# Norms of a power iteration on 21 partitions with one scan for the scales, and attention maxima of all quads copied by head

### Which function is being tuned?

```python
# 1: causal attention, 16 heads of 8, low-rank keys and values
c_kv = x @ W_DKV; k = c_kv @ W_UK; v = c_kv @ W_UV; q = x @ W_UQ
probs = softmax(where(causal, q k^T / sqrt(8), -inf)); x = layernorm(x + (probs v) @ W_O)
# 2: low-rank MLP with GELU
x = layernorm(x + gelu(x @ U1 @ V1 + b1) @ U2 @ V2 + b2)
# 3: linear recurrence with spectrally normalised A, B, C
for W in (A, B, C):
    u = ones / sqrt(128)
    for _ in range(10):
        v = W.T @ u; v = v / (norm(v) + 1e-12)
        u = W @ v;   u = u / (norm(u) + 1e-12)
    v = W.T @ u; v = v / (norm(v) + 1e-12)
    W = W / (u @ (W @ v))
h_t = h_{t-1} @ A.T + x_t @ B.T; x = layernorm(x + h_t @ C.T)
# 4: gated MLP with integer weights scaled by 1/127
x = layernorm(x + (silu(x @ wg.T) * (x @ wu.T)) @ wd.T)
```

### What was edited?

The squared norms are formed on 21 partitions and 3 columns; the roots are taken in that shape, and norms and squares are then transposed to 3 partitions by a new step, `spectral(8)`. One scan on VectorE makes all 21 scales in place of a chain of 20 steps and a first one on GpSimd. Quad 2 joins `DIRECT`: its maxima are transposed head by head (16 transposes, not 8), and copied by ScalarE for heads 0 and 1 and by VectorE for heads 2 and 3, with no transfer. The orders of the engines are new throughout.

```diff
-DIRECT = (0, 1, 3)
+DIRECT = (0, 1, 2, 3)
-WARM_START, WARM_ROWS = 5, 6
+WARM_START, WARM_ROWS = 5, 9
-        halves = sb("halves", [3, NORMS])
+        halves = sb("halves", [NORMS, 3])
-        nsq = sb("nsq", [3, NORMS])
-        nrm = sb("nrm", [3, NORMS])
+        nsq = sb("nsq", [NORMS, 3])
+        nrm = sb("nrm", [NORMS, 3])
 GpSimd:
-            nc.gpsimd.memset(pick[:, :, :], 0.0).then_inc(s_const, 1)
-            pool.wait_ge(s_const, 6)
-            for i in range(3):
-                nc.gpsimd.memset(pick[:, i, i:i + 1], 1.0).then_inc(s_const, 1)
...
-            def scale(k):
-                before = ones[0:3, 0:1] if k == 0 else scales[:, k - 1:k]
-                nc.gpsimd.tensor_scalar(scales[:, k:k + 1], before, eps_scaled[:, :], nrm[:, k:k + 1],
-                                        ALU.mult, ALU.add)._wait_ge(s_po, k + 3).then_inc(s_po, 1)
...
-            mask(0, 0); mask(0, 1); mask(0, 3); mask(0, 2); even_products(); odd_products(); mask(1, 0); roots()
-            mask(1, 1); scale(0); scale(1); scale(2); scale(3); scale(4); scale(5); scale(6); mask(1, 3); mask(1, 2)
-            scale(7); scale(8); scale(9); scale(10); mask(2, 0); mask(2, 1); scale(11); mask(2, 3); mask(2, 2)
-            scale(12); scale(13); scale(14); scale(15); scale(16); scale(17); scale(18); scale(19); scale(20)
-            sigma(0); sigma(1); sigma(2); root(0, 0); root(0, 1); root(0, 2); root(0, 3); root(1, 0); root(1, 1)
...
+            even_products(); odd_products(); mask(0, 0); mask(0, 1); mask(0, 3); mask(0, 2); roots(); sigma(0)
+            sigma(1); sigma(2); mask(1, 0); mask(1, 1); mask(1, 3); mask(1, 2); mask(2, 0); mask(2, 1); mask(2, 3)
+            mask(2, 2); root(0, 0); root(0, 1); root(0, 2); root(0, 3); root(1, 0); root(1, 1); root(1, 2); root(1, 3)
 ScalarE:
-            exp(8); exp(9); copy_spectral(4); dequant(1); dequant(2); copy_max(1, 0); copy_max(1, 1); exp(10); exp(11)
-            exp(12); copy_max(1, 2); copy_max(1, 3); exp(13); exp(14); copy_spectral(5); exp(15); exp(16); exp(17)
-            copy_spectral(6); exp(18); exp(19); copy_half(2, 0); copy_ctx(0); copy_half(2, 1); exp(20); exp(21)
+            copy_max(0, 2); copy_max(0, 3); exp(5); exp(6); exp(7); exp(8); exp(9); copy_spectral(6); dequant(2)
+            copy_max(1, 1); copy_max(1, 0); copy_max(1, 2); exp(10); copy_max(1, 3); exp(11); exp(12); exp(13)
+            exp(14); exp(15); exp(16); copy_max(2, 0); copy_max(2, 1); exp(17); exp(18); exp(19); exp(20); exp(21)
 VectorE:
             def sigma_recip():
-                v.reciprocal(sig[:, 1:2], nsq[:, NORMS - 1:NORMS])._wait_ge(s_mr, misc_freed("spectral", 6)).then_inc(s_sig, 1)
+                v.reciprocal(sig[:, 1:2], misc[0:3, 2 * NORMS - 1:2 * NORMS])._wait_ge(s_mf, misc_filled("spectral", 8)).then_inc(s_sig, 1)
+                v.tensor_tensor_scan(scales[:, :], eps_scaled[:, 0:1].to_broadcast([3, NORMS]), misc[0:3, 0:NORMS], 1.0,
+                                     ALU.mult, ALU.add)._wait_ge(s_po, 2).then_inc(s_mr, 1)
...
-            reduce(24); negate(2, 0); reduce(25); reduce(26); sigma_recip(); negate_low(2, 0); reduce(27); reduce(28)
-            reduce(29); negate(2, 1); negate_low(2, 1); reduce(30); reduce(31); reduce(32); reduce(33); reduce(34)
-            negate(3, 0); negate_low(3, 0); reduce(35); reduce(36); reduce(37); reduce(38); ctx_recip(0); reduce(39)
-            negate(3, 1); negate_low(3, 1); copy_ctx(1); ctx_norm(0); mask_last(0, 0); copy_max(3, 2); copy_max(3, 3)
-            mask_last(1, 0); copy_ctx(2); ctx_recip(1); mask_last(3, 0); ctx_norm(1); mask_last(0, 1); mask_last(2, 0)
-            mask_last(1, 1); mask_last(3, 1); ctx_recip(2); ctx_norm(2); copy_last_ctx(0); copy_last_ctx(1)
+            reduce(24); negate(2, 0); sigma_recip(); negate_low(2, 0); reduce(25); reduce(26); reduce(27); reduce(28)
+            reduce(29); negate(2, 1); reduce(30); negate_low(2, 1); reduce(31); copy_max(2, 2); reduce(32)
+            copy_max(2, 3); reduce(33); reduce(34); negate(3, 0); negate_low(3, 0); reduce(35); reduce(36); reduce(37)
+            reduce(38); reduce(39); negate(3, 1); copy_ctx(1); negate_low(3, 1); ctx_recip(0); mask_last(0, 0)
+            ctx_norm(0); mask_last(1, 0); mask_last(3, 0); copy_max(3, 3); copy_max(3, 2); mask_last(2, 0)
+            ctx_recip(1); copy_ctx(2); mask_last(0, 1); ctx_norm(1); mask_last(3, 1); mask_last(1, 1); ctx_recip(2)
 TensorE:
                 elif i == 6:
                     pe.wait_ge(s_mo, 2)
-                    pe.wait_ge(s_const, 9)
                     for m in range(3):
-                        last = mm(misc[0:3, 0:NORMS], pick[:, m, :], moments_sb[:, m, :], start=(m == 0), stop=(m == 2))
+                        last = mm(misc[0:NORMS, m:m + 1], moments_sb[:, m, :], ones[:, 0:1], start=True, stop=True)
                     last.then_inc(s_mf, 1)
+                elif i == 8:
+                    tr(misc[0:3, 0:NORMS], nrm[:, :], ident[0:NORMS, 0:NORMS])._wait_ge(s_po, 3)
+                    tr(misc[0:3, NORMS:2 * NORMS], nsq[:, :], ident[0:NORMS, 0:NORMS]).then_inc(s_mf, 1)
...
-            s2(26); s2(27); ctx_t(0); s2(28); s1(39); s2(29); pv(1, 3); pv(1, 2); s2(30); s2(31); s2(32)
-            warm_scores(0); pv(2, 0); pv(2, 1); max_t(3, 1); pv(2, 3); pv(2, 2); s2(33); s2(34); s2(35); ctx_t(1)
-            s2(36); warm_scores(1); s2(37); warm_scores(2); warm_scores(3); warm_scores(4); s2(38); s2(39); ctx_t(2)
-            pv(3, 0); pv(3, 3); pv(3, 1); pv(3, 2); warm_scores(5); residual(0, 0); residual(0, 1); spectral(7)
+            pv(1, 1); max_t(3, 0); s1(37); s2(29); s1(38); s1(39); pv(1, 3); pv(1, 2); s2(30); s2(31); ctx_t(0)
+            residual(0, 0); residual(0, 1); s2(32); s2(33); s2(34); pv(2, 0); max_t(3, 1); pv(2, 1); pv(2, 3)
+            pv(2, 2); s2(35); ctx_t(1); s2(36); s2(37); s2(38); warm_scores(0); warm_scores(1); s2(39); warm_scores(2)
+            warm_scores(3); ctx_t(2); pv(3, 0); pv(3, 1); pv(3, 3); pv(3, 2); spectral(7); warm_scores(4)
```

More of the change, by code:

```diff
@@ L83 @@
 PV_ORDER = (0, 1, 3, 2)
-WARM_START, WARM_ROWS = 5, 6
[L88 to L92, removed]
+WARM_START, WARM_ROWS = 5, 9
+MISC = [("spectral", 1), ("spectral", 2), ("spectral", 3), ("spectral", 4), ("spectral", 5), ("max_t", 0, 0),
+        ("max_t", 0, 1), ("spectral", 6), ("max_t", 1, 0), ("max_t", 1, 1), ("spectral", 8), ("max_t", 2, 0),
+        ("max_t", 2, 1), ("max_t", 3, 0), ("ctx_t", 0), ("max_t", 3, 1), ("ctx_t", 1), ("ctx_t", 2),
+        ("spectral", 7), ("power", 0), ("power", 1), ("power", 2), ("power", 3), ("power", 4), ("power", 5),
+        ("power", 6), ("power", 7)]
 def misc_filled(*what):
@@ L123, in exps_of_block @@
     return NT * n + 1 + max(p for p, t in enumerate(S2_ORDER[n]) if any(b == j and h in heads for b, h in TILES[t]))
-LAST_MASKS = [(0, 0), (1, 0), (3, 0), (0, 1), (2, 0), (1, 1), (3, 1)]
+LAST_MASKS = [(0, 0), (1, 0), (3, 0), (2, 0), (0, 1), (3, 1), (1, 1)]
 def last_masked(j):
@@ L176, in build_program @@
         causalT = sb("causalT", [P, P], BF16)
-        pick = sb("pick", [P, 3, 3])
         minus_half = sb("minus_half", [P, 1])
-        halves = sb("halves", [3, NORMS])
+        halves = sb("halves", [NORMS, 3])
         warm = sb("warm", [P, P], BF16)
@@ L485, in _ @@
             pool.wait_ge(s_se, 2)
-            nc.gpsimd.tensor_tensor(root_gain[:, :], gain[:, :], halves[:, 0:1], ALU.pow)._wait_ge(s_const, 11).then_inc(s_po, 1)
+            nc.gpsimd.tensor_tensor(root_gain[:, :], gain[:, :], halves[0:3, 0:1], ALU.pow)._wait_ge(s_const, 7).then_inc(s_po, 1)
             nc.gpsimd.tensor_scalar(eps_scaled[:, :], root_gain[:, :], EPS_NORM, None, ALU.mult)._wait_ge(s_po, 1).then_inc(s_po, 1)
@@ L511, in sigma @@
                     nc.gpsimd.tensor_tensor(sig[:, 0:1], scales[:, NORMS - 2:NORMS - 1], scales[:, NORMS - 1:NORMS],
-                                            ALU.mult)._wait_ge(s_po, NORMS + 3).then_inc(s_sig, 1)
+                                            ALU.mult)._wait_ge(s_mr, misc_freed("spectral", 8)).then_inc(s_sig, 1)
                 elif step == 1:
@@ L528, in root @@
                                         ALU.pow)._wait_ge(s_aggr[stage], i + 1).then_inc(s_root[stage], 1)
-            mask(0, 0); mask(0, 1); mask(0, 3); mask(0, 2); even_products(); odd_products(); mask(1, 0); roots()
-            mask(1, 1); scale(0); scale(1); scale(2); scale(3); scale(4); scale(5); scale(6); mask(1, 3); mask(1, 2)
-            scale(7); scale(8); scale(9); scale(10); mask(2, 0); mask(2, 1); scale(11); mask(2, 3); mask(2, 2)
-            scale(12); scale(13); scale(14); scale(15); scale(16); scale(17); scale(18); scale(19); scale(20)
-            sigma(0); sigma(1); sigma(2); root(0, 0); root(0, 1); root(0, 2); root(0, 3); root(1, 0); root(1, 1)
-            root(1, 2); root(1, 3); root(2, 0); root(2, 1); root(2, 2); root(2, 3); root(3, 0); root(3, 1); root(3, 2)
-            root(3, 3)
```

(95 more changed lines are left out.)

2 lines of the change are left out of this document (removed).

### What does the profiler show before the change?

How to read it: one execution, slowest core, us unless ns; L and a number is a source line. 1 busy time by engine, 2 the same in 40 slices (tenths; PEclk the granted TensorE clock), 3 DMA queues, 4 the chain that set the end, 5 groups by cost and what they waited for, 6 DMA issues and landing times.

```text
span 100.6 us, 2290 instructions; the slowest of 8 cores (98.7 to 100.6 us)
## 1 busy us (share of the span) xinstructions
PE 90.5 (90%) x719; PEld 61.5 (61%) x725; DVE 72.2 (72%) x277; ACT 53.0 (53%) x126; POOL 43.3 (43%) x92
## 2 busy tenths in 40 slices
PE   4899999869999899999679999999999999899950
PEld 1246674534563664445235558797769888799940
DVE  3738707999999989998935943953365898955761
ACT  2325250239998997499805949357996100134300
POOL 6950399860072049988987100800232000441240
PEclk9999999999999999999999999999999999999997
DMA  2910154722222210021000000000000000000001
GB/s 7 275 57 0 30 113 107 260 58 53 50 47 55 52 46 13 2 60 21 7 0 0 3 7 0 0 0 0 0 7 0 0 0 0 0 7 0 26 26 55
DMA packets 3751, 3.63 MB, mean 36 GB/s; under 512 B 948, under 2 KB 3164, under 8 KB 3740
## 3 DMA queue, kind: packets, MB, share of 16 engines
q1 hardware_dynamic: 3020, 1.98, 8.4%
q10 hardware_dynamic: 592, 1.38, 4.6%
q0 software_dynamic: 128, 0.13, 0.6%
HBM read 1.64 MB, written 0.26 MB: 19 GB/s over the span
## 4 chain that ended last, share of the span: by engine, by line
PE 65%; DVE 15%; DMA 5%; ACT 4%; another core or an unknown queue 4%; issue 3%; POOLq 1%; POOL 1%; ACTq 0%; DVEq 0%
PE bank_ctx L981 9%; PE bank_s L963 8%; PE bank_s L943 8%; PE bank_s L1173 6%; DMA wabc<-wabc_in 5%; PE bank_s L1134 4%; DVE summed L721 4%; DVE neg_max L732 3%; PE bank_misc L1014 3%; PE bank_s L1183 3%; PE bank_misc L1173 3%; PE bank_s L1090 2%; PE bank_misc L1025 2%; PE bank_misc L899 2%
## 5 line engine op out<-in xcount | busy, mean ns | idle before, releaser
L721 DVE CUSTOM_DVE_ANT_0 summed<-bank_s,fence 128x384 bf16<-128x384 f32 (+2 forms) x64 | 27.2, 485 | 4.6 <-remote 3.9
L527 POOL TENSOR_TENSOR rstd<-mv,minus_half 128x1 f32<-128x1 f32 x16 | 8.6, 549 | 33.8 <-DVE mv L800 33.7
L616 ACT ACTIVATE probs<-bank_s 128x512 f32<-128x512 f32 x40 | 20.5, 594 | 4.4 <-PE bank_s L963 3.9
L943 PE MATMUL bank_s<-qk_all 128*128 128x384 bf16 (+3 forms) x61 | 12.3, 296 | 0.4 <-issue 0.2
L963 PE MATMUL bank_s<-qk_all 128*128 128x384 bf16 (+3 forms) x61 | 12.4, 296 | 0.1
L981 PE MATMUL bank_ctx<-probs,v_aug 128*9 128x128 f32 (+3 forms) x128 | 10.7, 434 | 1.4 <-DVE ctx_sb L763 1.4
L522 POOL TENSOR_SCALAR_AFFINE_SELECT probs<-probs 128x512 f32<-128x512 f32 x12 | 7.4, 634 | 6.8 <-ACT probs L616 6.8
L963 PEld LDWEIGHTS bank_s<-qk_all 128*128 128x128 bf16 x64 | 5.2, 98 | 5.7 <-ACT probs L616 2.1
L795 DVE BATCH_NORM_STATS2 stats<-bank_s 128x6 f32<-128x128 f32 x16 | 4.5, 292 | 5.6 <-PE bank_s L1083 3.6
L803 DVE TENSOR_SCALAR xn<-bank_s,mv,rstd 128x128 f32<-128x128 f32 x16 | 6.3, 403 | 2.8 <-POOL rstd L527 2.7
L943 PEld LDWEIGHTS bank_s<-qk_all 128*128 128x128 bf16 x64 | 5.0, 99 | 5.1 <-DVE row_max L721 3.0
(11 more groups left out here) (177 smaller groups left out, 190.5 us busy)
## 6 DMA issues: line engine op xcount, KB each, us to landing
qk_all<-parts SPq DMA_DIRECT2D x40, 32.0 KB
wi<-wi_in ACTq DMA_DIRECT2D x1, 576.0 KB, 4.5
wabc<-wabc_in ACTq DMA_DIRECT2D x1, 384.0 KB, 5.2
xT<-xT_in ACTq DMA_DIRECT2D x1, 256.0 KB, 3.5
out<-xn SPq DMA_DIRECT2D x4, 64.0 KB, 1.6
qk_all<-parts ACTq DMA_DIRECT2D x4, 32.0 KB
qk_all<-parts POOLq DMA_DIRECT2D x4, 32.0 KB, 2.3
w<-w_in SPq DMA_DIRECT2D x1, 80.0 KB, 5.0
```

What stands on the lines that cost most here:

```text
L527: nc.gpsimd.tensor_tensor(rstd[:, stage, i:i + 1], mv[:, stage, i, 1:2], minus_half[:, :], ALU.pow)._wait_ge(s_aggr[stage], i + 1).then_in ...
L616: nc.scalar.activation(dst, src, ACT.Exp, scale=SCALE)._wait_ge(s_s2, k + 1).then_inc(s_exp, 1)
L721: last = v.tensor_tensor_reduce(out=parts_of_tile(summed, k, tile)[b][3], in0=scores, in1=fence[:, SEQ - cols:SEQ], scale=1.0, scalar=MASK ...
L943: last = mm(dst, queries_of(n, h)[:, i * P:(i + 1) * P], keys_of(n, h)[:, 0:cols], start=True, stop=True)
```

### How long did it take before?

| | us |
|---|---|
| median of 2 runs | 103.0 (102.81 to 103.18) |
| profiled execution | 102.16 |
| its span, slowest core | 100.6 |
| spans of the 8 cores | 98.7 to 100.6 |
| TensorE busy | 90.5 (90%) |
| VectorE busy | 72.2 (72%) |
| ScalarE busy | 53.0 (53%) |
| GpSimd busy | 43.3 (43%) |

### Faster or slower?

Slower: a run takes 1.2% more time than it did.

The changed kernel takes 104.27 us (median of 15 runs, 103.7 to 105.18), the kernel before beside it 103.15 us (14 runs, 102.47 to 104.0). The ratio is 1.012, 95% interval 1.0083 to 1.0157: slower by 1.2%, where 101.6 us was forecast.

The account below looks back on a forecast made before the run. VectorE was taken to hold the attention stage from about 16 to 49 us, with TensorE equally busy. +0.9 - 0.8 - 1.5 = -1.4 us took 103.0 to 101.6 us, range 100.0 to 103.5.

Parts of the forecast that it names:

- The sum: Whole kernel: +0.9 for later reductions, -0.8 for negations, -1.5 for last value products, -1.4 us in all; later stages counted nothing.
- The reductions end 0.9 us later: VectorE, attention stage: two quad 2 row copies (0.76 us) and one scan (0.2 us) end the reductions near 49.5 us.
- the forecast's own way to no gain: Both engines full: extra copies and eight more transposes push everything, VectorE's masks and copies hold the last products; 103.6 us.
- Most of the slow last negations goes: VectorE, quad 3 negations of 1.22 and 0.55 us: without GpSimd's scale steps most of 1.4 us goes, 0.8 counted.
- The last value products come 1.5 us nearer: End of attention: new order copies rows near 52.0 us, leaves ScalarE five exponentials instead of seven, about 1.5 us gained.
- The scan shortens nothing by itself: GpSimd's scale steps and root are off the path, their result needed five microseconds later; replacing them gains nothing directly.

### Why was the prediction wrong?

**The cause.** The change also raises the filler products ahead of the first scores from six to nine, and these three products are what made the kernel slower. With six put back and all else of the change kept, it took 103.39 us, a ratio to the kernel before of 0.9963 (0.9924 to 1.0001), against 1.012 (1.0083 to 1.0157) with nine. Counted from ScalarE's first copy of the queries, cores that ended at 91.69 us with six ended at 93.17 us with nine. Given to the kernel before, nine fillers moved the end on its cores from 91.75 to about 93.6 us and the median span of cores with a nearly full clock from 99.8 to 101.0 us. The time of the slowest core rose there by a ratio of 1.0025 only (0.9982 to 1.0068), which isn't clear of noise; in the kernel before, the slowest core was in 11 of 19 executions one with a mean clock below 0.99, which had lost its place already.

**What stays open in the time.** In the changed kernel 37 of 96 cores had a mean clock below 0.99, with six fillers put back 11 of 72, in the kernel before with nine 9 of 72. Each such core that was profiled had one stretch at half the clock long before its end. So a part of the 1.2% can come from more cores of this kind; no run shows how large it is, or why they are more frequent there.

**How 0.65 us became 1.5.** The fillers took 2.11 us instead of 1.46, and stood straight ahead of the first score product, so the reductions began 0.7 us later. Before, VectorE's first negation of maxima had begun 0.27 us ahead of GpSimd's 1.81 us clearing of quad 3's operands and took 0.19 us. Now it began inside the clearing, and its 1.26 us ended with it: by the sixth tile VectorE was 1.9 us behind. The Trainium skill, "SBUF — State Buffer", section "Who interferes with whom", says that a `tensor_scalar` of VectorE can take the port pair that it shares with GpSimd, and that whoever issues first keeps the other out for the whole instruction. The trace agrees: the negation ended at 22.79 us, the clearing at 22.76. With the clearing of the changed kernel cut in eight, four cores took 0.22 to 0.34 us for the negation and ended at 92.4 to 92.5 us. So on them the wait is worth 0.7 us of the 1.5, and the rest is the fillers' own delay. On the other four the negation got in only behind the last piece, 1.03 to 1.58 us after its start, so being kept out did not end there with one instruction of GpSimd. The same section says that an operation with two SBUF inputs isn't held up by one of GpSimd that only writes; here the trace agrees too, as the low negation took 0.17 us while the pieces of the clearing ran on.

**The step that failed: a missing term.** The sum held the copies, the negations and the new order, and no line for the fillers, which so counted as nothing, though the diff had them in its first rows; they cost 1.5 us on equal cores. The slowest profiled core of the kernel before carried the warning: its first negation took 1.63 us, on the seven other cores 0.17 to 0.20, and it alone ended at 93.3 us and not at 91.7 to 91.9. This step is about half of the miss: without the three fillers the forecast gain of 1.4 us would still have come to 0.06 us on equal cores, by the next step.

**"The reductions end 0.9 us later": too small, the second step that failed.** The prediction priced two row copies at 0.76 us together and the scan at 0.2 us by its own length, and counted no wait for what feeds them. With six fillers the last reduction started 2.36 us later than before (40.81 against 38.45 us from the copy). By the starts in between, 0.8 us came at the place of the scan and its transposes, where VectorE waited 0.55 us for TensorE while the scan itself took 0.17; 0.6 us came mostly from a low negation of quad 2 of 0.65 us instead of 0.17, which ended with GpSimd's masks (41.31 and 41.29 us on core 0), since the masks now came at that time; 1.1 us from the two copies, 0.42 us each and not 0.38, with the steps around them. Then 0.2 us came back. That the extra copies and transposes push everything was also the forecast's own way to no gain, 103.6 us; this half of it came true, the other, that the last products stay where they were, did not. Put alone into the kernel before, the copies by head made it slower, to 105.09 us (1.0136, 1.0084 to 1.0188): there VectorE waited 0.60 us for late transposes as well, and nothing paid it back.

**"Most of the slow last negations goes": right, and larger.** Over both they had cost 1.9 to 2.1 us on undisturbed cores before (0.48 and 1.46 us on core 4), and cost 0.3 us after. From the start of the last reduction to the end of the low negation the gain was 1.0 us, as a context copy now stands between the two negations; 0.8 us had been counted. With norms and scan alone changed, the low one fell from 1.46 to 0.55 us; this shows that the scale steps had a part in it, and the end from the copy stayed at 91.7 to 92.0 us.

**"The last value products come 1.5 us nearer": right.** From the end of the last low negation to ScalarE's table load, the stretch with the last exponentials, it was 7.44 us before (41.32 to 48.76 from the copy) and 5.98 us after, a gain of 1.46. Five exponentials were left behind the late rows instead of seven. The negation's own end, however, came 1.3 us later with six fillers and 2.8 us later with nine, where the sum had 0.1.

**The balance on equal cores.** Kernel before 91.75 us from the first copy. With six fillers, the end of the last low negation +1.33, from there to the table load -1.44, to the copy of the inverse sigmas -0.22, the stages behind it +0.28: 91.70 by this sum, 91.69 measured. Three more fillers: +1.48, which makes 93.17.

**The scan shortens nothing by itself: held on the cores.** With norms and scan alone the ratio was 0.9885 (0.9832 to 0.9937) over four executions, which would be 1.2 us. Cores with a nearly full clock had a median span of 99.6 us against 99.8: the transposes and the scan held VectorE up by 0.9 us, and the quicker low negation gave it back. What gave the rest of that ratio isn't settled; only two of its 32 cores had a clock below 0.99, against 29 of 152 of the kernel before, and that share may be chance.

### What carries over to other kernels?

Filler ahead of the first real product is on the path as soon as that product's operands are there: read what follows it without a pause, on every core. Where two engines meet at a shared resource, note how far the short operation lies ahead of the long one; 0.27 us was all that kept most cores of this kernel from a wait of over 1 us, and every delay upstream must be held against that distance. A kernel timed by its slowest core has to be compared core by core, from an event behind the input transfers, for a cost on the good cores can hide behind those that are already slow.

### What was not expected?

- With the clearing in one piece, the end of a core at full clock has two levels, with the start of the first negation as the switch. In the kernel with norms and scan alone, one execution had four cores at 91.7 to 92.0 us from the copy with negations of 0.19 to 0.20 us, and four at 93.5 to 93.6 us whose negations, begun 0.2 to 0.6 us later, took 1.48 to 1.78 us. A stretch at half clock led to the later level as well, without that wait: two cores of the changed kernel with six fillers, whose first reduction began 1.8 to 2.0 us late, came to the negation when the clearing was over or nearly so, took 0.18 and 0.22 us for it, and ended at 93.6 and 93.7 us.
- Cutting GpSimd's clearing into pieces of about 0.26 us does not let VectorE in at every seam: in the changed kernel the negation took 0.22 to 0.34 us on four cores, and 1.03 to 1.58 us on the other four.
- More filler didn't keep the clock up everywhere. On core 0 of the changed kernel the granted clock was 0.60 from 14 to 16 us and 0.55 in the next two, so most of that time was at 1.2 GHz and not 2.4, and the same nine fillers took 3.38 us. Before it fell TensorE had been busy 1.19 of 2 us from 10 to 12 us and 1.68 from 12 to 14; on two cores of the changed kernel with six fillers it fell too, with TensorE busy without a pause from 8 us on:

```profile
13.73 3.38 PE L847 MATMUL bank_s<-warm 128*128 128x512 bf16 x9
17.34 0.62 PE L935 MATMUL bank_s<-qk_all 128*128 128x512 bf16 x1 [0.22 <-issue]
```

- GpSimd's root of 63 numbers took 3.77 us as 3x21 and 0.88 us as 21x3, and VectorE's scan over 21 steps 0.17 us, where twenty scale steps on GpSimd had 6.8 us.
